# Gated attention and a mixture of experts on one core: ScalarE issues the expert weights' copies, and the order of gathers, padding writes and weight splits is altered

### What is the reference?

```python
x = x + tanh(g_xattn) * attention(layernorm(x), ctx, ctx, Wq, bq, Wk, bk, Wv, bv)   # x: 2 x 1024 x 256, ctx: 2 x 77 x 256
# mixture of experts, E = 8, top 2, hidden 1024
xn = (u - mean(u)) * rsqrt(var(u) + 1e-5) * gamma + beta          # u = layernorm(x)
probs = softmax(xn @ router_w.T / 1.5)
w, idx = top_k(probs, 2)
h = silu(xn @ W1[e]);  y = h @ W2[e]                              # for each expert e
x = x + tanh(g_ffn) * (sum over the two chosen experts of w * y + u)
```

### Which lines change?

ScalarE, and no longer SyncE, issues the copies of W1: those of tiles 1 and 2 before its first tile, then that of tile j+2 after silu and the upper part of the hidden values of tile j, with the table's entry read there. SyncE issues only the loads of weights, each as soon as its staging buffer is free. The 128 padding weights are written to `w_rows` by GpSimd near the start. The fourth gather is issued ahead of the first three weighs. ScalarE's splits of matrices 8 to 10 come before the softmax of the gates; VectorE's first split of each of the first seven tiles comes before the hidden split and no longer behind it. The loop has four turns of six tiles and six tiles are unrolled behind it, on all engines that use it.

```diff
-LATE_UPPER = [[8, 9, 10], [], [11], [12], [13], [14], [15]]
+ROUTING_UPPER = [8, 9, 10]
+LATE_UPPER = [[], [], [11], [12], [13], [14], [15]]
-STAGED = 10
@@ run_tiles
-            turns = (SURE - PEELED) // BODY
+            turns = (SURE - PEELED) // BODY - 1
...
             with eng.If(tiles_used(engine) > SURE):
+                if more:
+                    more()
@@ SyncE
-            def fetch(j, phase, turn, copies):
-                if isinstance(j, int) and j == 0:
-                    return
-                if isinstance(j, int):
-                    sp.wait_ge(w_lo_made, 2 * min(j, E - 1) + 1)
-                at, b = place(j), phase % 2
-                if not isinstance(j, int) or j > 2:
-                    sp.wait_ge(h_ready, j * 2 - 2)
-                sp.dma_start(w1_here[:, b, 0], w_hi[:, bass.ds(at, CHUNK)]).then_inc(w1_in[b], 16)
-                sp.dma_start(w1_here[:, b, 1], w_lo[:, bass.ds(at, CHUNK)]).then_inc(w1_in[b], 16)
-                if isinstance(j, int) and STAGED + j < NW:
-                    load_weights(STAGED + j)
-            for n in range(STAGED + 1):
+            for n in range(NW):
                 load_weights(n)
-            sp.wait_ge(etab_made, 1)
-            sp.wait_ge(z_written, 32)
-            run_tiles(sp, mybir.EngineType.SP, fetch, lambda n: None)
@@ GpSimd
-            pool.memset(edge[:, 0:1], 0.0).then_inc(const_made, 1)
+            pool.memset(edge[:, 0:1], 0.0).then_inc(edge_made, 1)
+            pool.wait_ge(edge_made, 1)
+            pool.dma_start(w_rows[UNUSED:UNUSED + P], edge[:, 0:1]).then_inc(pad_written, 16)
...
-            pool.wait_ge(w_written, 32)
+            pool.wait_ge(uT_ready, 1)
+            gather(3)
+            pool.wait_ge(pad_written, 16)
+            pool.wait_ge(w_written, 16)
             for j in range(3):
                 weigh(j)
...
-            pool.wait_ge(uT_ready, 1)
-            gather(3)
             for j in range(SURE):
@@ ScalarE
+            for n in ROUTING_UPPER:
+                upper(n)
             act.wait_ge(w_centred, 1)
             act.activation(top[:], top[:], ACT.Exp, scale=1.0 / TEMP).then_inc(w_exped, 1)
+            def fetch(j, b):
+                if isinstance(j, int):
+                    act.wait_ge(w_lo_made, 2 * min(j, E - 1) + 1)
+                at = place(j)
+                act.dma_start(w1_here[:, b, 0], w_hi[:, bass.ds(at, CHUNK)]).then_inc(w1_in[b], 16)
+                act.dma_start(w1_here[:, b, 1], w_lo[:, bass.ds(at, CHUNK)]).then_inc(w1_in[b], 16)
@@ ScalarE, step, behind silu and the upper part of the hidden values
+                if not isinstance(j, int) or 0 < j < SURE - 2:
+                    fetch(j + 2, phase % 2)
                 for n in late(LATE_UPPER, j + 1):
                     upper(n)
...
-            act.dma_start(w_rows[UNUSED:UNUSED + P], edge[:, 0:1]).then_inc(w_written, 16)
-            for n in late(LATE_UPPER, 0):
-                upper(n)
+            act.wait_ge(etab_made, 1)
+            act.wait_ge(z_written, 32)
+            for j in (1, 2):
+                fetch(j, j % 2)
@@ VectorE, step
                 prepare(j + 1, (s + 1) % 3)
+                for n in late(LATE_LOWER, j)[:1]:
+                    lower(n)
                 lower_hidden(j, s)
-                for n in late(LATE_LOWER, j):
+                for n in late(LATE_LOWER, j)[1:]:
                     lower(n)
```

More of the change, by code:

```diff
@@ L185, in gated_attention_moe @@
         w_in = [sem(f"w_in{n}") for n in range(NSTAGE)]
-        const_made, const_chain = sem("const_made"), sem("const_chain")
+        const_made, const_chain, edge_made, pad_written = (
+            sem(n) for n in ("const_made", "const_chain", "edge_made", "pad_written"))
         w_hi_made, w_lo_made = sem("w_hi_made"), sem("w_lo_made")
@@ L216, in gated_attention_moe @@
         N_ROWS, N_VECTORS = 6, 3
-        N_CONST = 10
+        N_CONST = 9
         x_view = x.rearrange("b (p i) d -> b p i d", p=P)
@@ L230, in weight_source, with run_tiles @@
             return w2[e].rearrange("(c p) n -> p c n", p=P)
-        def run_tiles(eng, engine, step, finish):
+        def run_tiles(eng, engine, step, finish, more=None):
             for j in range(PEELED):
                 step(j, j % BODY, j // 3, (j + 1) // 2)
-            turns = (SURE - PEELED) // BODY
+            turns = (SURE - PEELED) // BODY - 1
             with eng.Fori(0, turns) as i:
@@ L547, in _, with place @@
                 act.activation(coded[:, k, :, 0], at_tile[:, k], ACT.Copy, scale=choice_lane[:, k:k + 1]).then_inc(lanes_made, 1)
+            for n in ROUTING_UPPER:
+                upper(n)
             act.wait_ge(w_centred, 1)
             act.activation(top[:], top[:], ACT.Exp, scale=1.0 / TEMP).then_inc(w_exped, 1)
+            def place(j):
+                return nc.values_load(etab[0:1, bass.ds(j, 1)] if not isinstance(j, int) else etab[0:1, j:j + 1],
+                                      engines=(mybir.EngineType.Activation,), min_val=0, max_val=(E - 1) * 2 * CHUNK,
+                                      skip_runtime_bounds_check_because="the table's entries are clamped to the experts")
+            def fetch(j, b):
[4 more added lines that the diff above has]
+                act.dma_start(w1_here[:, b, 1], w_lo[:, bass.ds(at, CHUNK)]).then_inc(w1_in[b], 16)
             def step(j, phase, turn, copies):
@@ L572, in _, with more @@
             act.dma_start(w_rows[0:UNUSED].rearrange("(k p t) o -> p k (t o)", k=TOP, p=P), wts[:]).then_inc(w_written, 16)
-            act.dma_start(w_rows[UNUSED:UNUSED + P], edge[:, 0:1]).then_inc(w_written, 16)
-            for n in late(LATE_UPPER, 0):
-                upper(n)
+            act.wait_ge(etab_made, 1)
+            act.wait_ge(z_written, 32)
+            for j in (1, 2):
+                fetch(j, j % 2)
             def finish(n):
                 pass
-            run_tiles(act, mybir.EngineType.Activation, step, finish)
+            def more():
+                for j in range(SURE, TILES):
+                    fetch(j, j % 2)
+            run_tiles(act, mybir.EngineType.Activation, step, finish, more)
         @block.vector
```

### What does the profiler show before the change?

The page is one execution under the profiler, slowest core; times in us unless marked ns, Lnnn a source line. Parts: engine busy times, 40 slices in busy tenths (PEclk is TensorE's granted clock), DMA queues, the critical chain, the costliest instruction groups (busy, mean ns, idle before and its releaser), DMA issues.

```text
span 344.4 us, 8894 instructions
## 1 busy us (share of the span) xinstructions
PE 285.0 (83%) x3152; PEld 250.5 (73%) x3153; DVE 209.9 (61%) x547; ACT 147.3 (43%) x246; POOL 170.8 (50%) x158
## 2 busy tenths in 40 slices
PE   7788998912865786969998999899989998999640
PEld 2666787611364686959998999899989998999530
DVE  2878999989658197664645465546555555555300
ACT  1356978771464174614342534243434343434200
POOL 4323506203326345585666566666666666666520
PEclk9899988965788699989999999999999999999965
DMA  7963554684418989657877687777777777776226
GB/s 231 385 228 123 181 187 145 221 307 198 143 28 274 371 284 367 190 170 193 268 204 256 186 271 221 236 201 256 228 229 212 245 226 232 209 247 173 32 29 244
DMA packets 32579, 74.30 MB, mean 216 GB/s; under 512 B 4647, under 2 KB 18637, under 8 KB 32173
## 3 DMA queue, kind: packets, MB, share of 16 engines
q1 hardware_dynamic: 22544, 59.51, 46.7%
q0 software_dynamic: 8544, 9.99, 17.0%
q10 hardware_dynamic: 1469, 4.51, 3.3%
HBM read 27.06 MB, written 11.29 MB: 111 GB/s over the span
## 4 chain that ended last, share of the span: by engine, by line
PE 58%; DMA 14%; DVE 12%; issue 5%; POOL 4%; ACT 2%; SPq 1%; POOLq 0%; DVEq 0%; ACTq 0%
PE ps L999 9%; PE ps L1001 8%; PE ps L1000 8%; PE ps L1016 7%; PE ps L1017 7%; PE ps L1018 7%; DMA z_rows<-arena,dst 7%; DMA arena<-u_rows,src 6%; PE ps L981 2%; DVE arena L747 2%; POOL slot_w L392 2%; PE ps L894 2%; DMA xs<-in_x 2%; DVE w_lo L597 2%; DVE stats L604 2%
## 5 line engine op out<-in xcount | busy, mean ns | idle before, releaser
L999 PE MATMUL ps<-arena,xs 128*128 128x128 f16 x576 | 103.0, 224 | 6.4 <-issue 6.2
L1000 PE MATMUL ps<-arena,xs 128*128 128x128 f16 x576 | 103.0, 224 | 0.0
L1001 PE MATMUL ps<-arena,xs 128*128 128x128 f16 x576 | 103.0, 224 | 0.0
L558 ACT ACTIVATE ps<-ps 128x512 f32<-128x512 f32 x74 | 43.0, 581 | 132.6 <-PE ps L1001 132.6
L808 DVE SCALAR_TENSOR_TENSOR arena<-ps,arena 128x512 f16<-128x512 f32 x74 | 47.7, 686 | 80.6 <-ACT arena L564 78.2
L407 POOL DMA_INDIRECT z_rows<-arena,dst x37 | 59.9, 1618 | 71.0 <-DVE arena L801 62.4
L1016 PE MATMUL ps<-w_hi,arena 128*128 x296 | 81.7, 276 | 3.1 <-issue 3.1
L1017 PE MATMUL ps<-w_lo,arena 128*128 x296 | 81.5, 275 | 0.0
L1018 PE MATMUL ps<-w_hi,arena 128*128 x296 | 81.4, 275 | 0.0
L999 PEld LDWEIGHTS ps<-arena,xs 128*128 128x128 f16 x576 | 57.9, 101 | 9.3 <-issue 9.0
L1000 PEld LDWEIGHTS ps<-arena,xs 128*128 128x128 f16 x576 | 58.0, 101 | 0.2
(11 more groups left out here) (172 smaller groups left out, 327.9 us busy)
## 6 DMA issues: line engine op xcount, KB each, us to landing
xs<-w_hi SPq DMA_DIRECT2D x36, 512.0 KB, 3.3
xs<-w_lo SPq DMA_DIRECT2D x36, 512.0 KB, 4.4
stage<-in_L_ffn_W SPq DMA_DIRECT2D x16, 1024.0 KB, 6.5
xs<-in_x SPq DMA_DIRECT2D x4, 512.0 KB, 7.1
u_rows<-arena ACTq DMA_DIRECT2D x4, 512.0 KB, 5.4
z_rows<-xs ACTq DMA_DIRECT2D x1, 2048.0 KB, 6.3
out<-z_rows SPq DMA_DIRECT2D x2, 1024.0 KB, 6.5
arena<-u_rows,src POOLq DMA_INDIRECT x39, 4.0
```

Of the source, the lines that this page charges most:

```text
L558: act.activation(ps[:, 2 + half], ps[:, half], ACT.Silu, scale=1.0 / (W_SCALE * X_SCALE)).then_inc(silu_done, 1)
L999: pe.matmul(o, hi[:, part], xh[:, s, k], start=(k == 0), stop=False)
L1000: pe.matmul(o, hi[:, part], xl[:, s, k], start=False, stop=False)
L1001: ins = pe.matmul(o, lo[:, part], xh[:, s, k], start=False, stop=(k == KD - 1))
```

### How fast was the old version?

| what | value |
| --- | --- |
| time, median of 3 (lowest, highest) | 348.05 us (345.7, 349.06) |
| profiled execution: time, span | 346.19 us, 344.4 us |
| granted TensorE clock, mean | 0.915 |
| busy: TensorE, VectorE, GpSimd, ScalarE | 285.0, 209.9, 170.8, 147.3 us |
| DMA | 74.30 MB, mean 216 GB/s |
| first matmul of tiles 0, 1, 2 and 7 | 95.2, 100.8, 114.9, 151.7 us |
| copy of gates, copy of padding to `w_rows`: issued, us to landing | 91.88, 3.9; 92.29, 8.5 |
| SyncE's first two copies of W1 issued, for tiles 1 and 2 | 90.41, 104.29 us |

### What happened to the run time?

Change in run time: -3.9%.

The changed kernel takes 334.88 us (median of 4, 332.24 to 341.13) against 348.05 (median of 4 as well): a ratio of 0.9606, with a 95% interval from 0.9522 to 0.969. It is faster by 13.2 us.

The account below looks back on a forecast made before the run. TensorE was taken to bound the kernel from 165 us on (152.23 of 156 us busy). Terms -7 + 1.5 + 1 + 0.5 = -4 took 348.05 to about 344, and a better clock to 343 us, range 336 to 350.

Parts of the forecast that it names:

- one chain: Between 101 and 150 us: padding write, then weighs, then the fourth gather, issued at 106.70 us, stops TensorE.
- The stop ahead of tile 2: TensorE waiting for gathers before tile 2; its first product should begin near 108 us instead of 114.9, minus 7 us.
- The early splits use idle time: Splits of weights moved earlier on ScalarE and VectorE fill idle time; no gain or cost was counted.
- 1.5 us given back: Adds into DRAM wait for each earlier add and the same megabytes go into less time: plus 1.5 us.
- The two small terms: A better clock after a shorter stop, 1 us gained; ScalarE's extra issuing beside a split, plus 0.5 us.
- The better clock: A shorter stop of TensorE should leave a better clock, worth another 1 us, from about 344 to 343.
- the half microsecond for ScalarE's issuing: ScalarE's extra issuing of copies beside a split may pace the first tiles: plus 0.5 us.
- Plus 1 us for the unrolled tiles: In six unrolled tiles TensorE reads the table twice a tile, where the loop mostly reads it once: plus 1 us.
- The way to the other side: W1 copies issued too late could cost 28 tiles 0.4 us each, ending near 354 us; slower by over 1%: 0.15.
- the other part of the 1.5 us: GpSimd waits for each earlier add into DRAM once adds come earlier; counted within the plus 1.5 us.

### Why was the prediction right in direction and wrong in size?

What was forecast: from 348.05 us a gain of 5 us, to 343, mostly because tile 2 would no longer wait for the fourth gather. What was measured: 334.88 us, a gain of 13.2 us.

**The main cause.** The start of the tiles was held by three waits that overlapped, and the change removes all three; the prediction saw one chain there and gave the order of the splits nothing. The waits are the fourth gather, behind the padding write and three weighs; tile 2's copy of W1, behind a late load on SyncE; and VectorE's lower splits, behind the hidden split, on which the late loads, the preparation of the next rows and, later, the copies of W1 depend. With the gathers and padding alone the kernel took 343.36 us, about 5 less; with the new order of splits alone 347.10, no clear gain. With the gathers and padding put back the changed kernel took 340.93 us, with the copies put back 340.66, and with the splits' order put back 347.47, nearly the whole gain. The losses of the three put back one by one (6.0, 5.8 and 12.6 us) add up to 24.4 us of a gain of 13.2, and that is how parts behave that wait for one another. The first two losses are at the edge of the noise (a second set of four executions of the changed kernel had a median of 339.66 us); the third is clear of it.

**The stop ahead of tile 2: right mechanism, mis-sized, and not one chain.** The prediction had 7 us from tile 2's earlier start; measured from the first turned rows it was 9.0 (22.68 to 13.72 us). It called the stop one chain, the gather's, and named the late copy beside it without a price of its own. With the gather and padding alone, tile 2 started only 3.2 us earlier: its W1 was issued at 108.59 and 109.19 us, behind a load, and it began at 116.54. With the copies alone back on SyncE the profile names the wait, 7.71 us from issue to landing, for tile 2's W1.

**"The early splits use idle time", counted as nothing: the step that failed.** The upper splits do use idle time: ahead of the softmax of the gates ScalarE waited 10.10 us for VectorE in the kernel before and 4.72 us in the changed one. But busy time is not the question, order is, and with the old order put back 12.6 us were lost, with tile 8 starting 12.9 us later (68.75 us after the first turned rows, and 55.81 in the changed kernel). ScalarE and VectorE do their work in a fixed order, and the change put on ScalarE copies that need VectorE's splits. When only VectorE's lower split stood behind the hidden split, as before, ScalarE was idle for 4.91 us around the issue of tile 7's copies, with tile 6's silu queued behind, and TensorE stood 6.25 us ahead of tile 7. With all splits in their old order, tile 0's silu began 10.0 us after the first turned rows, where it was 6.1 in the kernel before, and ScalarE waited 4.64 us for a late load in front of another silu. The Trainium skill, in "Perfetto Trace Analysis", section "Tensor Engine Instruction (MATMUL, LD_WEIGHTS)", says in an aside that ScalarE, VectorE and GpSimd take their instructions strictly first in, first out; these rows agree. So the new order of splits is above all what lets the other parts pay: alone, in the kernel before, it brought tile 8 forward by 4.2 us, of which 2.7 were gone by tile 36, and the time stayed the same.

**"1.5 us given back": the crowding of DMA had the wrong sign.** The 1.5 us stood for two things, megabytes squeezed into less time and adds that wait for each other; the adds come further down. From tile 2 to tile 8 another 1.8 us were won (10.8 in all by tile 8's start). The two kernels from the first turned rows on, for 9 us and up to tile 8 (us, busy time of TensorE, its weight loads, VectorE, ScalarE and GpSimd, granted clock, DMA share, GB/s), before:

```profile
92.22:101.22 9.00, 5.38 (x67) 4.05 (x67) 4.22 (x11) 7.48 (x7) 0.79 (x2) 1.00 0.37 124
92.22:158.84 66.62, 50.16 (x578) 45.12 (x578) 42.89 (x66) 31.66 (x40) 33.23 (x24) 0.90 0.73 240
```

And after:

```profile
92.64:101.64 9.00, 7.37 (x107) 6.37 (x108) 6.79 (x12) 2.74 (x5) 6.82 (x6) 1.00 0.89 307
92.64:148.45 55.81, 47.53 (x577) 42.52 (x577) 43.74 (x68) 26.62 (x37) 27.15 (x22) 0.94 0.86 289
```

The same 16 MB went through in 55.8 us, at 289 GB/s, where it had been 66.6 us, at 240 GB/s. In the first 9 us the DMA engines were busy 0.89, and had been 0.37; tile 2's copy and the next load were issued in that time, and before at 104.29 and 103.45 us only. Full queues alone were not enough: with only VectorE's order put back the share in those 9 us was 0.83, and tile 8 started 67.9 us after the first turned rows, no earlier than before. An estimate of contention has to look at what the engines leave unused, and in this stretch that was a lot. Cutting most of the late loads' bytes out of the kernel before gave 342.73 us, so the traffic or the time at which those loads land does count for something.

**The two small terms.** The better clock, counted as 1 us, had the right sign: from the first turned rows to tile 8 the granted clock was 0.94, and 0.90 before. What it was worth no run separates, nor the half microsecond for ScalarE's issuing: it spends 0.49 and 0.57 us on a tile's two copies, and the tiles still came earlier.

**"Plus 1 us for the unrolled tiles": wrong sign.** The six tiles unrolled behind the loop take 5.52 us each, the same as those inside a turn of it: the second read of the table does not show. What shows is the turn of the loop: in the kernel before, the first tile of a turn takes 6.57 to 6.63 us, 1.1 more. One turn fewer saves 1.1 us. In three kernels with the new loop and the copies on ScalarE, and some other part put back, tiles 8 to 36 took 156.1 to 156.7 us, 2.7 to 3.3 less than the 159.4 of before; the turns that remain cost 0.4 to 0.8 us there. With the copies alone back on SyncE they cost 1.0 to 1.1 again, so that part belongs to the copies' place.

**The way to the other side did not come about.** It was that copies issued after silu and the upper parts would land too late for every tile. Tiles 26 to 36 take 5.52 us each with the copies on ScalarE, one of 5.83 apart. Of the 7.5 us that it counted from silu to landing, rows show 1.8 and 4.4; in the changed kernel the second copy of tile 7 was issued 0.9 us after the upper parts had ended.

**The adds, the other part of the 1.5 us.** The prediction said that GpSimd would wait for each earlier add. In both profiles of the changed kernel (341.13 and 342.19 us) that shows, and it cost more than was counted: tiles 8 to 25 took 6.17 and 5.93 us each instead of 5.73, and from tile 8 to tile 36 the two lost 6.6 and 2.1 us. GpSimd waited 26.8 and 11.9 us between 150 and 260 us for the landing of the add before, 1.7 in the kernel before. The other traces fit: where tile 8 starts within 62.5 us of the first turned rows, tiles 8 to 25 take 5.81 to 6.17 us, and where it starts later, 5.61 to 5.74. That tiles which come earlier outrun the chain of adds is the likely reading, but no run changed the adds alone, and an add also took longer to land (5.0 us in the median, 3.8 in the kernel before). That the executions of 332.24 and 331.63 us lack this loss is an estimate from the sum, and no trace of one was taken: -10.8 by tile 8 and about -3 in the loop make -13.8, so about 334.

### What carries over to other kernels?

Where a stage stops, follow each thing that the stopped instruction needs back to its issue, and not only the one that came last: a wait that ended a little before the last one becomes the price as soon as the last one is gone. When a DMA issue moves to an engine that computes, what it waits for becomes a wait of everything behind it on that engine: first make sure that the producers are early. And when the front of a pipeline gets faster, look at the serial chain behind it (here, it seems, the adds), since that is where the gain can go back.

### What did the runs show of the hardware?

Moving 72 copies from SyncE's queue to ScalarE's moved bytes between queues and left the DMA engines' work nearly as it was. The page's queues before:

```profile
q1 hardware_dynamic: 22544, 59.51, 46.7%
...
q10 hardware_dynamic: 1469, 4.51, 3.3%
```

After:

```profile
q10 hardware_dynamic: 11693, 42.27, 32.7%
q1 hardware_dynamic: 12176, 21.76, 19.7%
```

Together they take 50.0% of the 16 engines' span of 344.4 us and 52.4% of 339.3 us, for 64.0 MB each. The Trainium skill, in "DMA: Bandwidth & Descriptors", section "Issuing engines are not separate DMA queues", says that a DMA runs on the same 16 engines whichever engine issues it, and that a second issuer saves only issuing time; the shares agree. What came with the second issuer here was another order of waits.
